# Expert stage of an audio tower: biases on a constant coordinate, logits between the two halves of expert products, last add on GpSimd

### What does this kernel compute?

```python
h = h + attn(layernorm(h))                      # stage before: frequency filter
x = layernorm(h)                                # no gain, no offset
gam = mean(ins @ gamma_w.T)                     # 8 values, the same for all rows
bet = einsum('nh,ehd->ed', ins, beta_w) / 16    # 8 x 128
logits = x @ gate_w + mean(ins @ rmod_w)        # 8 per row
probs = softmax(logits); keep the largest two of each row -> combine
eo = einsum('nl,eld->end', x, expert_w) + expert_b
mod = gam * eo + bet
h = h + einsum('ne,end->nd', combine, mod)
```

### What does the change do?

Three things. (1) The layer norm's output has mean zero over its 128 columns, so column 0 is the negative sum of the others. The weights of the experts and of the gate are projected accordingly in the preparation (`centre`), and column 0 of the normalised rows is set to 1, once; row 0 of the weights then carries the biases. The bias product, its transpose, its copy and its two adds go. (2) TensorE makes the first half of the expert products ahead of the logits. (3) GpSimd makes the last add; VectorE's order in an iteration is new. Cut to the core (the semaphores' declarations are left out):

```diff
 # preparation, TensorE
+            pe.wait_ge(p_ce, 3)
+            for at, e0 in ((3, 0), (4, E // 2)):
+                mm(bank[at][:, :], centre, wx[:, e0:e0 + E // 2, :].rearrange("p e d -> p (e d)"), start=True, stop=True)
+            mm(bank[5][0:1, 0:E], insmean, rmod, start=True, stop=True)
+            mm(bank[6][:, 0:E], inswide, gamT, start=True, stop=True)
+            mm(bank[6][:, E:2 * E], centre, gatew[:, :], start=True, stop=True)
 ...
 # GpSimd, phase_c
                     nc.gpsimd.tensor_tensor(C_u[:, :, 0, :], C_u[:, :, 0, :], C_u[:, :, 1, :], ALU.add)\
                         .then_inc(c_add2, 1)
+                    pool.wait_ge(c_add2, b + 1)
+                    pool.wait_ge(c_stt, E * (b + 1))
+                    nc.gpsimd.tensor_tensor(h[:, b], C_h[(r - 4) % 4], C_u[:, :, 0, :], ALU.add).then_inc(c_out, 1)
 # TensorE, phase_c
-                b = t - 5
-                    pe.wait_ge(c_cT, b + 1)
-                    for c in range(C):
-                        last = mm(bank[7][0:P, 128 + c * D:128 + (c + 1) * D], C_cT[s], bmod[:, c, :],
-                                  start=True, stop=True)
-                    last.then_inc(c_B, 1)
 ...
+                b = t - 4          # first half: now ahead of the logits of t - 3
+                    for c in range(C):
+                        wait(pe, c_stt, E * b - 1 + c)
+                        mm(bank[3 + 2 * c][0:P, :], C_xT[(r - 4) % 4][:, c * P:(c + 1) * P],
+                           wx[:, 0:E // 2, :].rearrange("p e d -> p (e d)"),
+                           start=True, stop=True).then_inc(c_E, 1)
 ...
-                    pe.wait_ge(c_c, b + 1)
-                    wait(pe, c_hb, b)
-                    tr(bank[7][0:C * E, 0:P], C_c[s].rearrange("p c e -> p (c e)"), ident[0:P, 0:P])\
-                        .then_inc(c_CT, 1)
 # ScalarE, phase_c
-                    normalise(b, C_h[(r - 2) % 4], [C_x[s][:, c, :] for c in range(C)], C_sc[s], c_sc, c_x)
+                    normalise(b, C_h[(r - 2) % 4][:, :, 1:], [C_x[s][:, c, 1:] for c in range(C)], C_sc[s], c_sc, c_x)
 ...
-                    act.wait_ge(c_CT, b + 1)
-                    wait(act, c_B, b - 1)
-                    copy(C_cT[s], bank[7][0:C * E, 0:P]).then_inc(c_cT, 1)
 ...
+                    act.wait_ge(c_c, b + 1)
 # VectorE, phase_c (new order: sum, reciprocal, mask and weights of t-4 as before, then)
-                    v.tensor_tensor(acc, bank[7][0:P, 128:128 + C * D].rearrange("p (c d) -> p c d", c=C), acc,
-                                    ALU.add).then_inc(c_hb, 1)
-                    v.tensor_tensor(h[:, b], C_h[(r - 5) % 4], C_u[:, :, 0, :], ALU.add).then_inc(c_out, 1)
                 b = t - 1
                     dve.wait_ge(c_I, b + 1)
                     wait(dve, c_out, b - 3)
                     v.tensor_tensor(C_h[(r - 1) % 4], bank[0][0:P, 0:C * D].rearrange("p (c d) -> p c d", c=C),
                                     h[:, b], ALU.add).then_inc(c_h, 1)
+                    measure(chunks(C_h[(r - 1) % 4]), C_st[(r - 1) % 2], c_bn)
+                b = t - 4
+                    dve.wait_ge(c_c, b + 1)
+                    combine(b, [0])
+                b = t - 1
+                    condense(b, chunks(C_h[(r - 1) % 4]), C_st[s], C_mv[s], c_bn, c_mv)
+                b = t - 4
+                    combine(b, range(1, E // 2))
+                b = t - 3          # logits copied, largest, difference, chosen, match_replace: all at the end
+                    dve.wait_ge(c_L, b + 1)
+                    v.tensor_copy(C_lg[s][:, :, 0:E], bank[2][0:P, 0:C * E].rearrange("p (c e) -> p c e", c=C))\
+                        .then_inc(c_lg, 1)
 ...
```

More of the change, by code:

```diff
@@ L88, in audio_tower @@
     Q4 = 4
-    PREP, MAIN = 16, 17
+    PREP, MAIN = 18, 16
     U, LEAD, TAIL = 4, 8, 6
@@ L135, in audio_tower @@
         crow = sb("crow", [P, D])
-        rgrow = sb("rgrow", [P, E])
-        bmod = sb("bmod", [C * E, C, D])
         slotno = sb("slotno", [P, K])
@@ L173, in audio_tower @@
         w_main = sem("w_main")
-        w_zero = sem("w_zero")
-        w_eb = sem("w_eb")
+        p_ce = sem("p_ce")
+        p_rt = sem("p_rt")
         c_set = sem("c_set")
@@ L193, in audio_tower @@
         (c_G, c_I, c_h, c_bn, c_mv, c_ve, c_rstd, c_x, c_T, c_xT, c_L, c_lg, c_m8, c_sel, c_mr, c_sub, c_exp,
-         c_sum, c_cu, c_c, c_CT, c_cT, c_B, c_hb, c_E, c_stt, c_act, c_add1, c_add2, c_out) = [
+         c_sum, c_cu, c_c, c_E, c_stt, c_act, c_add1, c_add2, c_out) = [
             sem(s) for s in ("c_G c_I c_h c_bn c_mv c_ve c_rstd c_x c_T c_xT c_L c_lg c_m8 c_sel c_mr c_sub "
-                             "c_exp c_sum c_cu c_c c_CT c_cT c_B c_hb c_E c_stt c_act c_add1 c_add2 "
+                             "c_exp c_sum c_cu c_c c_E c_stt c_act c_add1 c_add2 "
                              "c_out").split()]
@@ L224, in audio_tower @@
         inswide = piece(D, D)
-        inssel = piece(D, C * E * C * E)
+        centre = piece(D, D)
         rmod = piece(D, E)
         gam_w = piece(E, D)
-        gamT = piece(D, C, E)
+        gamT = piece(D, E)
         gamrow = piece(D, E)
-        gamcol = piece(C * E, 1)
         beta = piece(D, E, D)
-        ebz = piece(C * E, C, D)
         borow = piece(P, D)
         b1row = piece(P, D)
+        piece = carve(narrow, 4500)
+        ebrow = piece(1, E, D)
         piece = carve(wide)
@@ L294, in audio_tower @@
         C_c = [piece(P, C, E) for _ in range(2)]
-        C_cT = [piece(C * E, P) for _ in range(2)]
         C_G = [piece(NF, 2, D) for _ in range(2)]
@@ L359, in _ @@
                     (borow, rows(bo, P)), (b1row, rows(b1, P)),
-                    (wx[:, :, :], expert_w.rearrange("e l d -> l e d"))]
+                    (wx[:, :, :], expert_w.rearrange("e l d -> l e d")),
+                    (gatew[:, :], gate_w), (ebrow, expert_b.unsqueeze(0))]
             for dst, src in prep:
@@ L364, in _ @@
                     (g1row[:, :], rows(g1, P)), (bfrow[:, :], rows(bf, P)), (barow[:, :], rows(ba, P)),
-                    (wf[:, :], Wf), (wa[:, :], Wa), (gatew[:, :], gate_w), (wg[:, :], Wg),
+                    (wf[:, :], Wf), (wa[:, :], Wa), (wg[:, :], Wg),
                     (fwd[:, 0, :, :], tab_fwd_cos.rearrange("(c p) f -> p c f", c=C)),
@@ L374, in _ @@
                 sp.dma_start(dst, src, allow_slow_non_contiguous=True).then_inc(w_main, 16)
-            sp.wait_ge(w_zero, 1)
-            for c in range(C):
-                sp.dma_start(ebz[c * E:(c + 1) * E, c, :], expert_b).then_inc(w_eb, 16)
             def load(t, r):
@@ L414, in _ @@
             nc.gpsimd.memset(mhalf[:, :], -0.5).then_inc(c_set, 1)
-            nc.gpsimd.memset(ebz, 0.0).then_inc(w_zero, 1)
             nc.gpsimd.memset(mshift[:, :], -SHIFT)
-            nc.gpsimd.memset(inssel, 0.0)
             nc.gpsimd.memset(ninv, 1.0 / NI)
@@ L553, in _ @@
             last.then_inc(p_lin, 1)
[L554 to L561, removed]
+            pe.wait_ge(p_ce, 3)
[4 more added lines that the diff above has]
+            mm(bank[6][:, E:2 * E], centre, gatew[:, :], start=True, stop=True)
+            for at, e0 in ((7, 0), (0, E // 2)):
+                last = mm(bank[at][0:1, :], insmean, beta[:, e0:e0 + E // 2, :].rearrange("p e d -> p (e d)"),
+                          start=True, stop=True)
             last.then_inc(p_mm, 1)
@@ L566, in phase_a @@
                     pe.wait_ge(w_main, 16 * MAIN)
-                    pe.wait_ge(p_cp, 6)
+                    pe.wait_ge(p_cp, 2)
+                    pe.wait_ge(p_rt, 7)
                     pe.wait_ge(p_tl, 9)
@@ L682, in phase_c @@
                     pe.wait_ge(k_cp, 7)
-                b = t - 5
-                if is_live(b, N):
-                    s = (r - 5) % 2
-                    pe.wait_ge(c_cT, b + 1)
-                    for c in range(C):
-                        last = mm(bank[7][0:P, 128 + c * D:128 + (c + 1) * D], C_cT[s], bmod[:, c, :],
-                                  start=True, stop=True)
-                    last.then_inc(c_B, 1)
                 b = t - 1
@@ L700, in phase_c @@
                     last.then_inc(c_I, 1)
+                b = t - 4
+                if is_live(b, N):
+                    for c in range(C):
[3 more added lines that the diff above has]
+                           start=True, stop=True).then_inc(c_E, 1)
                 b = t - 3
@@ L982, in phase_c @@
                     s = (r - 4) % 2
-                    act.wait_ge(c_CT, b + 1)
-                    wait(act, c_B, b - 1)
-                    copy(C_cT[s], bank[7][0:C * E, 0:P]).then_inc(c_cT, 1)
-                b = t - 4
-                if is_live(b, N):
-                    s = (r - 4) % 2
                     wait(act, c_add1, b)
+                    act.wait_ge(c_c, b + 1)
                     for c in range(C):
@@ L1097, in _ @@
             v.tensor_copy(affine[:, 0:1], cols[:, 1:2]).then_inc(p_af, 1)
+            v.tensor_copy(centre, ident[:, :]).then_inc(p_ce, 1)
```

(75 more changed lines are left out.)

### Where does the old version spend its time?

One profiled execution on the slowest core, in us unless ns is written; L12 is line 12 of the kernel. 1 busy time (PEld: TensorE's weight loads), 2 busy tenths in 40 slices (PEclk: granted clock), 3 DMA queues, 4 the chain that ended last, 5 costly groups with the idle time before them and its releaser, 6 DMA issues.

```text
span 1879.1 us, 43834 instructions
## 1 busy us (share of the span) xinstructions
PE 1673.4 (89%) x10854; PEld 1371.7 (73%) x10854; DVE 1471.5 (78%) x5867; ACT 1024.0 (54%) x2690; POOL 1019.5 (54%) x1875
## 2 busy tenths in 40 slices
PE   3999999998888879999999888885399999999997
PEld 3899999997776755665656477774378888888886
DVE  2999999996888858888888879999766666666662
ACT  0655655564667646666666567773254444444441
POOL 1777667764777735555555466663454444444440
PEclk8999999999899989999999989997699999999999
DMA  5111011100000000000000000000000000000000
GB/s 127 35 30 31 29 30 31 29 29 5 1 0 0 0 1 1 0 0 0 0 0 0 1 1 0 0 0 1 0 9 17 17 14 16 16 16 14 15 17 25
DMA packets 55005, 26.19 MB, mean 14 GB/s; under 512 B 8349, under 2 KB 54441, under 8 KB 54953
## 3 DMA queue, kind: packets, MB, share of 16 engines
q1 hardware_dynamic: 54952, 25.58, 4.9%
HBM read 17.48 MB, written 8.09 MB: 14 GB/s over the span
## 4 chain that ended last, share of the span: by engine, by line
PE 71%; DVE 17%; issue 6%; ACT 2%; SPq 2%; POOL 1%; DVEq 1%; DMA 0%; ACTq 0%; POOLq 0%
PE bank L714 6%; PE bank L867 6%; PE bank L576 6%; PE bank L608 6%; PE bank L842 6%; PE bank L726 6%; PE bank L856 4%; PE bank L698 4%; PE bank L834 4%; PE bank L594 3%; PE bank L598 3%; DVE E_xl L1519 3%; PE bank L878 3%; PE bank L618 3%; DVE narrow L1131 3%
## 5 line engine op out<-in xcount | busy, mean ns | idle before, releaser
L525 POOL TENSOR_TENSOR narrow<-E_P,gates 124x488 f32<-124x488 f32 x128 | 125.9, 1005 | 176.9 <-PE bank L878 176.9
L437 POOL TENSOR_TENSOR narrow<-narrow,mhalf 124x2 f32<-124x2 f32 (+1 forms) x256 | 209.7, 819 | 20.1
L1549 DVE TENSOR_SCALAR wide<-bank,b2col 128x244 f32<-128x244 f32 x128 | 60.4, 472 | 153.1 <-PE bank L842 153.1
L435 POOL TENSOR_TENSOR narrow<-narrow,epsilon 124x2 f32<-124x2 f32 (+1 forms) x256 | 76.7, 300 | 185.3 <-DVE narrow L1139 182.5
L1059 ACT ACTIVATE narrow<-bank,b1col 128x244 f32<-128x244 f32 x256 | 104.7, 460 | 116.8 <-PE bank L834 116.8
L993 ACT ACTIVATE narrow<-bank,narrow 124x128 f32<-124x128 f32 x512 | 138.9, 382 | 38.5 <-PE bank L726 38.5
L446 POOL TENSOR_TENSOR narrow<-narrow,mhalf 124x2 f32<-124x2 f32 x192 | 139.8, 728 | 15.1
L443 POOL TENSOR_TENSOR narrow<-nought,narrow 124x2 f32<-124x2 f32 x192 | 37.4, 195 | 199.7 <-DVE narrow L1139 198.3
L608 PEld LDWEIGHTS bank<-wide 128*124 128x124 f32 x1024 | 121.5, 187 | 31.9 <-issue 29.3
L468 POOL TENSOR_TENSOR wide<-wide,narrow 124x512 f32<-124x512 f32 x128 | 130.3, 1038 | 11.9 <-DVE narrow L1191 11.9
L1078 ACT COPY wide<-bank 122x496 f32<-122x496 f32 x128 | 67.2, 575 | 125.0 <-PE bank L878 125.0
(11 more groups left out here) (216 smaller groups left out, 4680.7 us busy)
## 6 DMA issues: line engine op xcount, KB each, us to landing
wide<-in_x_dram SPq DMA_DIRECT2D x64, 64.0 KB
wide<-in_x_dram SPq DMA_DIRECT2D x64, 62.0 KB
out_dram<-h SPq DMA_DIRECT2D x64, 62.0 KB
wide<-in_x_dram SPq DMA_DIRECT2D x64, 61.5 KB
out_dram<-h SPq DMA_DIRECT2D x64, 61.5 KB
w<-in_L_ffn_W_dram SPq DMA_DIRECT2D x1, 1024.0 KB
wide<-in_L_ffn_beta_w_dram SPq DMA_DIRECT2D x1, 512.0 KB
wx<-in_L_ffn_expert_w_dram SPq DMA_DIRECT2D x1, 512.0 KB
```

Source lines behind the costliest of these rows:

```text
L437: nc.gpsimd.tensor_tensor(rstd, ve, mhalf[0:ve.shape[0], 0:ve.shape[1]], ALU.pow).then_inc(r_sem, 1)
```

### What were the times without the change?

| | |
|---|---|
| median of 3 runs | 1880.59 us |
| the profiled execution, its span | 1881.05 us, 1879.1 us |
| busy share TensorE / VectorE / ScalarE / GpSimd | 89% / 78% / 54% / 54% |
| granted TensorE clock, mean | 0.97 |
| L722, transpose of the weights, mean | 272 ns |
| L1288, add of the biases, and L1308, last add, mean | 424 and 425 ns |
| L1328 (two of 155 ns), L1338 (158 ns), L1340 (163 ns): router steps on VectorE | |

### Faster or slower?

Change in run time: +1.4%.

The changed kernel takes 1905.70 us, the median of 4 runs (1904.65 to 1906.75), beside 1880.55 us before (4 runs): 1.0138 times as long, 95% interval 1.0122 to 1.0154. It is slower by 25 us.

What follows compares the result with a forecast made beforehand. A closed chain through VectorE and GpSimd was to bound the expert stage at 6.2 to 6.3 us an iteration, 0.31 us more than before; times 63 gives +20 us, so 1900 us, range 1884 to 1916.

Steps and rivals of the forecast that it cites:

- the ring: Expert stage, residual add through aggregation, GpSimd's root and three adds to the next residual add: 6.2 to 6.3 us an iteration.
- The sum: Expert stage: 6.2 to 6.3 us an iteration, 0.31 us more than before; times 63 gives +20 us.
- from the residual add to the end of the aggregation: VectorE in the expert stage: 1.37 us before; router steps leave, the first expert sum enters, so about 1.65 us.
- the hand-overs: Passing work between engines in the expert stage's closed chain: 0.3 us an iteration.
- The root: GpSimd in the expert stage, from the aggregation's end to the first add's start: 1.48 us.
- Two things bound it nearly equally: Expert stage before the change, 5.94 us an iteration: TensorE's successive products and a chain through VectorE and GpSimd bound it.
- the other side: Expert stage: GpSimd overlaps VectorE's next iteration, TensorE's saving of about 0.75 us an item sets pace; about 1833 us; faster: 0.17.
- the preparation: Ahead of the expert stage: changes by a few us at most, left out of the forecast.

### Why was the prediction right?

**What bounds the stage after the change: right.** The forecast was that the change takes about 0.75 us of TensorE's work an item away (it held 0.74 us of the chain before) and yet makes the kernel slower, because a ring, a closed chain of steps through VectorE and GpSimd, gets longer. The residual add of an item waits until the item four before it is written out; that write is GpSimd's last add, it stands behind GpSimd's root, and the root waits for the aggregation that follows the residual add. The main cause is this ring: 6.47 us in the iteration shown and 6.41 in the mean, where TensorE had paced 5.94 us before. Opened by a buffer of its own for the last first-half sum, with the same working instructions in the same order, the kernel took 1868.99 us instead of 1905.70: the closed ring costs 37 us over the next limit, which is VectorE's own sequence. With the ring open, all that was changed is a gain of 0.7% on the kernel before (interval 0.5 to 0.9%).

**The ring is the limit, and not VectorE's sequence or TensorE's waits as such.** With the aggregation put ahead of the first expert sum, which shortens the ring and leaves VectorE the same work, the kernel took 1886.80 us, 19 us less. With the ring opened VectorE keeps its instructions and their order, and 37 us go. With the logits' difference taken from PSUM, which shortens the instruction most held up on VectorE from 794 to 175 ns, it took 1905.94 us, no less; but the next instruction inherited the hold-up, so that this run alone would not exclude VectorE. TensorE's idle 1.26 us before its first product is what a late VectorE leaves: with the ring opened its matmuls' idle time there fell from 76 to 39 us in all.

**Size: right, a little low, and in part by luck.** The forecast was 1900 us in a range of 1884 to 1916; it is 1905.70. The sum took 6.2 to 6.3 us for the ring. Two terms were too small: from the residual add to the end of the aggregation it takes 1.78 us and not 1.65, and the hand-overs take 0.59 us and not 0.3. Of these the wait of GpSimd's last add for its own add before is 0.25 us, where between the first two adds it is 0.09. The root took 1.35 us and not 1.48. Together 0.25 us more in the iteration shown; the mean over the stage is 6.41 us. So the stage's iterations cost 30 us more than before, where the sum had 20. That the total is off by 6 us and not by 10 comes of 4.3 us gained ahead of the first product and behind the stage, which no term of the sum had.

**"Two things bound it nearly equally": only half right.** TensorE was the limit by itself: busy for 300.0 of the 300 us from 760 to 1060, and from 945 to 959 us the chain of waits of the kernel before is TensorE from end to end. The ring was close (VectorE waited 0.73 us for GpSimd in the iteration shown) but had room left: GpSimd's first add, behind the root, still waited for ScalarE in 50 of the 64 items, 24.1 us in all.

**What the other side would have been worth: wrong.** The way to a faster kernel was priced at 1833 us, with TensorE's remaining work as the pace. With the ring open VectorE comes first: its own sequence takes 5.63 us in an undisturbed iteration (seen with eight buffers for the residual add's output), 5.81 in the mean of the opened kernel, against about 5.2 for TensorE, and so the opened kernel stands at 1869. The same limit showed when the last add was put back on VectorE: 1900.64 us, 6.31 us an iteration, about the 5.63 with the add's 0.42 and 0.23 of waiting for it.

**Left out rightly: the preparation.** The stage's first residual add starts at 688.8 us, 689.4 before: the preparation, and all else ahead of the stage, moved it by 0.6 us. The first expert product, which now stands ahead of the logits, starts 2.1 us earlier (697.3 against 699.4 us). Behind the stage another 2.2 us come back, whose cause stays open.

### What carries over to other kernels?

Before a step is moved to an idle engine, follow who waits for its result in the next iterations: GpSimd was 54% busy, and the add still lengthened a chain on which the next item's first step waits. Add up the whole ring, with hand-overs of about 0.1 to 0.25 us each here, and compare it with the busiest engine's work. Then ask what ends the wait. In this kernel the add put back on VectorE gave 5 us, an earlier aggregation 19, and one more pair of buffers, which ends the wait, 37. The sequence of the engine behind the ring tells beforehand how much that can give: it said 1857 us, and 1869 was measured.

### What did the runs show of the hardware?

Two things that I had not expected. VectorE's small difference of two inputs in SBUF (124x16), a router step, takes 158 ns in the mean before and 794 ns after, where it starts while GpSimd's first add runs, and it ends when that add ends: in the iteration after that is shown with the result the add goes from 954.52 to 955.78, and the timeline has the difference from 955.07 to 955.82:

```profile
955.07 0.75 DVE L1330 TENSOR_TENSOR narrow<-narrow 124x16 f32<-124x16 f32 x1
```

The Trainium skill says so on its page "SBUF — State Buffer", in the section "Who interferes with whom": a VectorE instruction with two SBUF inputs contends with a GpSimd instruction that reads SBUF, and the port pair that the two engines share is an exclusive lock. This case's trace agrees: 158 ns free of it, 794 ns behind the add, 175 ns with one input in PSUM. Nor was the kernel before free of it: there another small step of two such inputs, the product that makes the weights, took 409 ns in the mean and 176 at its median; after the change it takes 274 in the mean. In the run with one input in PSUM the copy that came next took 704 ns where it had 157, and it too ends with GpSimd's add (954.68 and 954.66 us in one iteration). It reads one input only, so two inputs in SBUF are not the only way into this hold-up.

And unrolling a loop from four to eight items made each return to its start cost VectorE 4.7 us of idle time, where the loop of four shows 0.2 us. TensorE stood idle 3.62 us there too, and in the 6 us that followed (975 to 981 us) its granted clock was 0.50, the 1.2 GHz level: the four first-half products took 3.77 us where they take 1.98. The queue that loads instructions had more to do (page, DMA queues, first after, then with the loop of eight):

```profile
q14 instruction: 27, 0.22, 0.0%
```

```profile
q14 instruction: 61, 0.50, 0.1%
```

These are 34 packets and 0.28 MB more, for seven passes of the loop. From 760 to 1060 us this queue moved nothing in the changed kernel and 29 packets with the loop of eight, three of them at one of its returns, near 969.7, 972.3 and 974.8 us. The Trainium skill, "Runtime: NRT & Kernel Launch", section "Instruction fetch mechanics", says that a taken branch to code outside a window of two pages has to fetch the target first. The packets fit that; which engine's code they were for was not traced, so the cause of the idle time is argued and not shown.
